# Seven low-ranked experts of a mixture-of-experts block as three joined units

### What is the reference?

```python
h = patches @ w.T + b                      # 32 x 64 tokens, 192 features; class token in front
h = h + attention(layernorm(h))            # 12 heads, rotary, sinks, rezero
xt = layernorm(h).reshape(-1, 192)
scores = softmax(xt @ gate_w.T)            # 32 experts
topk_w, topk_idx = top_k(scores, 2)
topk_w = topk_w / (topk_w.sum(-1) + 1e-20)
a = gelu(xt @ W1[e] + b1[e])               # 192 -> 512
a = gelu(a @ W2[e] + b2[e])                # 512 -> 512
z = a @ W3[e] + b3[e]                      # 512 -> 64
y = z @ Wl[e] + bl[e]                      # 64 -> 192
h = h + sum over the two experts of topk_w * y
```

### What does the change do?

The widths of ranks 25 to 28 become 64 and of ranks 29 to 31 become 32. These seven are taken in three units (three experts of 32 tokens; two of 64; two of 64) that run inside the positions of ranks 3, 6 and 9 and the ones after them. In a unit the tokens are stationary and the weights move: each member writes its own PSUM partitions, 512 columns wide; the bias is a broadcast tensor that VectorE adds, one GELU covers the unit, and four transposes bring the result back for the next layer. A fifth weight slot lies over tensors that the embedding and attention stages use. GpSimd's wait for the padding moves from ahead of the pipeline to the first scatter, in step 6. Some semaphores are merged.

```diff
@@ -35,7 +35,7 @@
 SLOTS = SPARE1 + P
 RESULTS = NT * P * 2
 
-WIDTHS = (344, 328, 304, 256, 216, 216, 192, 184, 176, 168, 160, 144, 136) + (P,) * 19
+WIDTHS = (344, 328, 304, 256, 216, 216, 192, 184, 176, 168, 160, 144, 136) + (P,) * 12 + (64,) * 4 + (32,) * 3
 WMAX = max(WIDTHS)
 PARTS = -(-WMAX // P)
 FILLED = PARTS * P
@@ -44,7 +44,25 @@
 LOOP_START, LOOP_TURNS = 8, 2
 LOOP_END = LOOP_START + 4 * LOOP_TURNS
 OUT_GROUPS = [(1, 5), (5, 9), (9, 13), (13, 15), (15, 17)]
-RING = 4
+RING = 5
+SPARE_SLOT = 3
+SINGLES = 25
+JOINT = (((29, 0, 32), (30, 32, 32), (31, 64, 32)), ((25, 0, 64), (26, 64, 64)), ((27, 0, 64), (28, 64, 64)))
+JOINT_AT = (3, 6, 9)
+UNITS = []
+for _k in range(SINGLES):
+    UNITS.append((_k,))
+    if _k in JOINT_AT:
+        UNITS.append(tuple(m[0] for m in JOINT[JOINT_AT.index(_k)]))
+ORDER = [k for u in UNITS for k in u]
+TURN = {k: i for i, k in enumerate(ORDER)}
+UNIT = {k: i for i, u in enumerate(UNITS) for k in u}
+JOINED = [m[0] for g in JOINT for m in g]
+LINKS = 15
 
 
 C_ID, C_TRI, C_ROPE_C, C_ROPE_S = 0, P, 2 * P, 2 * P + 2 * HD
...
@@ -121,12 +139,13 @@
         arena = sb("arena", [P, 8 * DP])
         scratch = arena[:, 0:2 * DP]
         tokw = scratch[0:HALF, :].rearrange("p (c n) -> p c n", c=2)
-        tokwT = sb("tokwT", [P, GROUPS, D])
+        early = sb("early", [P, 3840])
+        tokwT = early[:, 0:GROUPS * D].rearrange("p (g n) -> p g n", g=GROUPS)
         tokb = sb("tokb", [P, D])
         scalec = sb("scalec", [HALF, 2])
         biasc = sb("biasc", [HALF, 2])
-        wa = sb("wa", [HALF + 1, 2, 3 * D])
-        was = sb("was", [HALF + 1, 2, 3 * D])
+        wa = early[0:HALF + 1, 1536:1536 + 6 * D].rearrange("p (c n) -> p c n", c=2)
+        was = early[0:HALF + 1, 1536 + 6 * D:1536 + 12 * D].rearrange("p (c n) -> p c n", c=2)
         wp = sb("wp", [HALF + 1, 2, D])
...
@@ -234,12 +253,24 @@
         packed_i = sb("packed_i", [1, EXPERTS], i32)
         tiles_i = sb("tiles_i", [1, 1], i32)
 
-        W1 = [sb(f"W1_{i}", [HALF, 2, HID]) for i in range(RING)]
-        W2 = [sb(f"W2_{i}", [P, 4, HID]) for i in range(RING)]
-        blocks = [W2[RING - 1][:, 2 * i:2 * i + 2, :].rearrange("p a (j n) -> p (a j) n", j=4) for i in range(2)]
-        W3 = [sb(f"W3_{i}", [P, 4, BOT]) for i in range(RING)]
-        WL = [sb(f"WL_{i}", [P, D]) for i in range(RING)]
+        W1 = [sb(f"W1_{i}", [HALF, 2, HID]) for i in range(RING - 1)]
+        W1.append(early[0:HALF, 0:2 * HID].rearrange("p (c n) -> p c n", c=2))
+        W2 = [sb(f"W2_{i}", [P, 4, HID]) for i in range(RING - 1)]
+        W2.append(early[:, 2 * HID:6 * HID].rearrange("p (c n) -> p c n", c=4))
+        blocks = [W2[SPARE_SLOT][:, 2 * i:2 * i + 2, :].rearrange("p a (j n) -> p (a j) n", j=4) for i in range(2)]
+        W3 = [sb(f"W3_{i}", [P, 4, BOT]) for i in range(RING - 1)]
+        W3.append(early[:, 6 * HID:6 * HID + 4 * BOT].rearrange("p (c n) -> p c n", c=4))
+        WL = [sb(f"WL_{i}", [P, D]) for i in range(RING - 1)]
+        WL.append(early[:, 6 * HID + 4 * BOT:6 * HID + 4 * BOT + D])
+        b1p, b2p = probs[0][:, 0:HID], probs[1][:, 0:HID]
+        hj = pT[0][:, 0:4, :].rearrange("p c n -> p (c n)")
+        hjT = pT[1][:, 0:4, :]
+        xjT = qT[0]
+        zj = xT[0][:, 0, :]
+        xj = row[0]
         pad = sb("pad", [P, PARTS, ROW])
 
...
-                    sp.wait_ge(sem("l4"), k - RING + 1)
+                slot, chunks = i % RING, len(parts(k))
+                if i >= RING:
+                    sp.wait_ge(sem("l4"), i - RING + 1)
                 load_first(slot, e, sem(f"w1_in{slot}"))
-                if k == 0:
-                    for i in range(NT - 4, NT):
-                        scattered(sp, i, i)
+                if i == 0:
+                    for n in range(NT - 4, NT):
+                        scattered(sp, n, n)
+                if i >= 4:
+                    load_rest(slot, e, sem(f"w2_in{slot}"))
+                if k >= SINGLES:
+                    load_joined(k, e, base)
+                    return
                 if k >= 4:
-                    load_rest(slot, e, sem(f"w2_in{slot}"), sem(f"w3_in{slot}"))
                     sp.wait_ge(sem(f"sent{k % 4}"), sent(k - 4))
-                sp.dma_start(xs[k % 4][:, 0:n, :], slots[bass.ds(base, n * P), :].rearrange("(c p) d -> p c d", p=P)).then_inc(sem(f"xs_in{k % 4}"), 16)
-                if k < 4:
-                    load_rest(slot, e, sem(f"w2_in{slot}"), sem(f"w3_in{slot}"))
+                sp.dma_start(xs[k % 4][:, 0:chunks, :], slots[bass.ds(base, chunks * P), :].rearrange("(c p) d -> p c d", p=P)).then_inc(sem(f"xs_in{k % 4}"), 16)
+                if i < 4:
+                    load_rest(slot, e, sem(f"w2_in{slot}"))
 
             sp.wait_ge(sem("table"), 2)
-            for k in range(RING - 1):
-                load_expert(k)
+            for i in range(SPARE_SLOT):
+                load_expert(i)
 
             sp.wait_ge(sem("most"), 1)
 
...
@@ -502,7 +569,6 @@
                 if isinstance(k, int) and k == 5:
                     norm1_scale(1)
 
-            pool.wait_ge(sem("filled"), 16)
...
@@ -574,14 +640,32 @@
 
             overflow(pool, spare_tile)
 
-            for k in range(EXPERTS):
-                pool.wait_ge(sem("y_out"), k + 1)
-                if k:
-                    pool.wait_ge(sem(f"sent{(k - 1) % 4}"), sent(k - 1))
-                for c, rows in parts(k):
-                    pool.indirect_dma_start(
-                        out=results, out_offset=bass.IndirectOffsetOnAxis(ap=xs[k % 4][0:rows, c, D:D + 1].bitcast(u32), axis=0),
-                        in_=yb[k % 3][0:rows, c, :], in_offset=None).then_inc(sem(f"sent{k % 4}"), 16)
+            def send(src, ids, done):
+                pool.indirect_dma_start(out=results, out_offset=bass.IndirectOffsetOnAxis(ap=ids.bitcast(u32), axis=0),
+                                        in_=src, in_offset=None).then_inc(done, 16)
+            def all_gone(u):
+                k = UNITS[u][-1]
+                if k < SINGLES:
+                    pool.wait_ge(sem(f"sent{k % 4}"), sent(k))
+                else:
+                    pool.wait_ge(sem("joint_sent"), joint_sent(k))
+            for u, members in enumerate(UNITS):
+                pool.wait_ge(sem("y_out"), u + 1)
+                if u:
+                    all_gone(u - 1)
+                if len(members) == 1:
+                    k = members[0]
+                    for c, rows in parts(k):
+                        send(yb[u % 3][0:rows, c, :], xs[k % 4][0:rows, c, D:D + 1], sem(f"sent{k % 4}"))
+                else:
+                    for m, k in enumerate(members):
+                        if m:
+                            pool.wait_ge(sem("joint_sent"), joint_sent(members[m - 1]))
+                        rows = WIDTHS[k]
+                        send(yb[u % 3][0:rows, m, :], xj[m][0:rows, D:D + 1], sem("joint_sent"))
 
 
...
@@ -757,8 +841,14 @@
 
             overflow(act, spare_tile)
 
-            for k in range(EXPERTS):
+            def joint_gelu(g, n):
+                act.wait_ge(sem("joint"), link(g, n - 1))
+                rows = joint_rows(g)
+                act.activation(hj[0:rows, :], hj[0:rows, :], ACT.Gelu).then_inc(sem("joint"), 1)
+            for k in range(SINGLES):
                 W = WIDTHS[k]
+                g = joint_at(k)
                 for m in range(4):
                     act.wait_ge(sem("l1"), 4 * k + m + 1)
...
@@ -767,9 +857,13 @@
                     if m == 0 and k:
                         act.wait_ge(sem("l3"), k)
                     act.activation(h2b[:, m, 0:W], PS[:, L2_BANKS[m], 0:W], ACT.Gelu, bias=b12s[:, 4 + m, k:k + 1]).then_inc(sem("g2"), 1)
-            act.wait_ge(sem("g_w"), 6)
+                    if m == 1 and g is not None:
+                        joint_gelu(g, 5)
+                if g is not None:
+                    joint_gelu(g, 10)
+            act.wait_ge(sem("gates"), 10)
             for i, (n0, n1) in enumerate(OUT_GROUPS):
                 act.wait_ge(sem(f"res_in{i}"), 16)
                 for n in range(n0, n1):
...
@@ -1182,29 +1275,110 @@
             def layer4(k):
 
 
-                slot = k % RING
+                slot = TURN[k] % RING
                 pe.wait_ge(sem("z"), 2 * k + 2)
                 for c, rows in parts(k):
                     bank, at = (0, c * D) if c < 2 else (7, 0)
                     ins = pe.matmul(PS[0:rows, bank, at:at + D], zb[0:BOT + 1, c * P:c * P + rows], WL[slot][0:BOT + 1, :], start=True, stop=True)
                 ins.then_inc(sem("l4"), 1)
 
+            def joint_turn_rows(g, k):
+                pe.wait_ge(sem("g1"), 4 * k + 2)
+                pe.wait_ge(sem("joint_in"), joint_in(g))
+                for m, (pos, at, rows) in enumerate(JOINT[g]):
+                    for q in range(2):
+                        ins = pe.transpose(PS[0:HALF, 2, q * P + at:q * P + at + rows], xj[m][0:rows, q * HALF:(q + 1) * HALF],
```

(200 more changed lines are left out.)

57 lines of the change are left out of this document (29 added, 28 removed).

### What did one profiled run look like?

The page is one execution under the profiler, slowest core; times in us unless marked ns, Lnnn a source line. Parts: engine busy times, 40 slices in busy tenths (PEclk is TensorE's granted clock), DMA queues, the critical chain, the costliest instruction groups (busy, mean ns, idle before and its releaser), DMA issues.

```text
span 539.2 us, 11373 instructions
## 1 busy us (share of the span) xinstructions
PE 486.7 (90%) x3913; PEld 420.6 (78%) x3914; DVE 217.3 (40%) x727; ACT 230.6 (43%) x554; POOL 140.1 (26%) x260
## 2 busy tenths in 40 slices
PE   1998986999999989789999999999999999999930
PEld 1987984777788767676667899888899999999920
DVE  3534632687788788721111111121222222222217
ACT  2744633566666755112222233333444444444414
POOL 0000100257667757730022222121221111111110
PEclk9999997799999999969999999999999999999975
DMA  8833793001000000169555557668589989998528
GB/s 237 270 117 111 243 381 136 0 2 33 23 24 31 29 15 32 39 179 278 147 157 155 153 164 214 201 180 253 172 278 253 302 246 297 253 283 259 135 92 279
DMA packets 66474, 89.64 MB, mean 166 GB/s; under 512 B 21750, under 2 KB 35936, under 8 KB 66422
## 3 DMA queue, kind: packets, MB, share of 16 engines
q1 hardware_dynamic: 61652, 80.23, 49.9%
q0 software_dynamic: 3792, 7.42, 4.0%
q10 hardware_dynamic: 978, 1.33, 0.9%
HBM read 70.41 MB, written 18.55 MB: 165 GB/s over the span
## 4 chain that ended last, share of the span: by engine, by line
PE 78%; DMA 10%; issue 4%; DVE 3%; POOL 3%; ACT 1%; ACTq 0%; POOLq 0%; SPq 0%; DVEq 0%
PE PS L1170 28%; PE PS L1160 14%; DMA slots<-pad 5%; PE PS L786 5%; PE PS L832 4%; PE PS L1179 4%; PE PS L1189 3%; PE PS L961 3%; PE PS L789 2%; PE PS L1149 2%; PE PS L820 2%; PE PS L977 2%; PE PS L897 2%; PE PS L930 2%; PE PS L916 1%
## 5 line engine op out<-in xcount | busy, mean ns | idle before, releaser
L1170 PE MATMUL PS<-arena,W 128*128 128x128 f32 (+12 forms) x1024 | 163.6, 308 | 0.0
L1170 PEld LDWEIGHTS PS<-arena,W 128*128 128x128 f32 x1024 | 140.1, 191 | 17.3 <-issue 9.6
L769 ACT ACTIVATE arena<-PS,b12s 128x128 f32<-128x128 f32 (+12 forms) x128 | 50.9, 397 | 149.3 <-PE PS L1170 149.3
L582 POOL DMA_INDIRECT results<-arena x48 | 45.8, 954 | 239.8 <-DVE arena L1651 128.5
L1160 PE MATMUL PS<-arena,W 96*128 96x128 f32 (+12 forms) x512 | 78.0, 305 | 0.0
L1160 PEld LDWEIGHTS PS<-arena,W 96*128 96x128 f32 x512 | 69.9, 192 | 4.8 <-issue 0.4
L764 ACT ACTIVATE arena<-PS,b12s 128x128 f32<-128x128 f32 (+12 forms) x128 | 50.8, 397 | 27.5 <-PE PS L1160 20.3
L1642 DVE COPY arena<-PS 64x128 f32<-64x128 f32 (+12 forms) x32 | 10.6, 331 | 112.6 <-PE PS L1179 112.6
L832 PE MATMUL PS<-tokwT,arena 128*128 128x192 f32 x256 | 44.3, 327 | 0.9 <-issue 0.5
L832 PEld LDWEIGHTS PS<-tokwT,arena 128*128 128x128 f32 x256 | 41.2, 190 | 1.4 <-issue 0.8
L1651 DVE COPY arena<-PS 128x192 f32<-128x192 f32 (+1 forms) x32 | 14.0, 439 | 67.1 <-PE PS L1189 67.1
(11 more groups left out here) (258 smaller groups left out, 695.3 us busy)
## 6 DMA issues: line engine op xcount, KB each, us to landing
W<-in_L_ffn_W_dram SPq DMA_DIRECT2D x32, 1024.0 KB, 7.3
W<-in_L_ffn_W_dram SPq DMA_DIRECT2D x32, 384.0 KB, 4.1
slots<-pad SPq DMA_DIRECT2D x1, 9312.0 KB, 29.6
arena<-in_x_dram SPq DMA_DIRECT2D x16, 512.0 KB, 4.7
W<-in_L_ffn_W_dram SPq DMA_DIRECT2D x32, 128.0 KB
W<-results SPq DMA_DIRECT2D x3, 768.0 KB, 6.1
arena<-slots SPq DMA_DIRECT2D x10, 194.0 KB, 2.5
arena<-slots SPq DMA_DIRECT2D x19, 97.0 KB, 5.0
```

The costliest lines, as they stand in the source:

```text
L582: pool.indirect_dma_start(out=results, out_offset=bass.IndirectOffsetOnAxis(ap=xs[k % 4][0:rows, c, D:D + 1].bitcast(u32), axis=0), in_=yb ...
L769: act.activation(h2b[:, m, 0:W], PS[:, L2_BANKS[m], 0:W], ACT.Gelu, bias=b12s[:, 4 + m, k:k + 1]).then_inc(sem("g2"), 1)
L1170: ins = pe.matmul(PS[:, L2_BANKS[m], 0:W], W2[slot][:, q, m * P:(m + 1) * P], h1b[:, q, 0:W], start=(q == 0), stop=(q == 3))
```

### How fast was the old version?

| | before |
|---|---|
| time, median of 3 | 542.26 us |
| profiled execution, its time | 542.17 us |
| its span | 539.2 us |
| TensorE matmul busy | 486.7 us (90%), 3913 records |
| VectorE, ScalarE, GpSimd busy | 217.3, 230.6, 140.1 us |
| DMA moved | 89.64 MB, mean 166 GB/s |
| chain that ended last | TensorE 78%, DMA 10% (the padding 5%) |

### Did it help?

Change in run time: +3.9%.

| | before | after |
|---|---|---|
| time, median | 542.08 us (4 runs, 540.98 to 546.45) | 565.96 us (4 runs, 560.63 to 569.73) |
| ratio | | 1.0386, 95% interval 1.0322 to 1.0449 |
| profiled execution, time and span | 542.17, 539.2 us | 568.56, 566.8 us |
| mean granted clock | 0.957 | 0.924 |
| TensorE records | 3913 | 3685 |

A forecast was written before the change was run, and what follows sets the result against it. The prediction took TensorE to bound the expert stage: 47.7 us removed less 34 us for units nets 14 us; with 2.4 us from the padding's wait and perhaps 1 or 2 us by clock, about 18 us saved: 524 us, 8 in 10 between 515 and 534.

The forecast's parts named there:

- TensorE bounds the stage; seven narrow experts are worth 47.7 us, and the units cost 34 us: Expert stage: TensorE is the limit; removing seven 128-wide experts takes 47.7 us off, three units add 34 us, stalls included.
- Alternating output partitions hide a third: Units' joined matmuls: overlap of about a third across output partitions; two 512-column records take perhaps 0.5 us, not 0.88 us.
- 1 us of stalls a unit, for the chain through VectorE and ScalarE: In each unit: TensorE stalls 1 us for the chain through VectorE and ScalarE, counted within the units' 34 us.
- The wide positions around the units have room for their weights: Wide experts around the units: the units' weight loads fit there; no time was added for them.
- The padding's wait gives 2.4 us, and 1 or 2 us by the clock: GpSimd's first rotary sum: starts 2.4 us earlier; a shorter TensorE gap may return 1 or 2 us more by clock.
- The rival named for the other side: Narrow experts: tokens exceed the width, overflow runs extra tiles; without joined overlap too, near 550 us; slower by over 1%: 0.04.

### Why was the prediction wrong?

**The main cause.** In the changed kernel TensorE stood 38.8 us for small transfers: 19.6 us for the bias rows of two units and 19.2 us for token rows. They were late because they came in order on SyncE's queue, behind waits of SyncE (19.7 us for the unit before to be scattered, 20.2 us for scatters of earlier experts, 69.5 us for a free weight slot) and behind 1.5 MB of weights each. Three edits that change only the tiles, the wait for the unit's scatters and the order of these transfers, none of the sums and none of the bytes, took most of it back, step by step:

| kernel | median, us | ratio to before | profiled span, us | TensorE waiting for transfers, us |
|---|---|---|---|---|
| the change | 565.96 | 1.0386 | 566.8 | 38.8 |
| + no wait for the unit's scatters | 555.32 | 1.0228 | 554.6 | 26.2 |
| + rows and biases ahead of the same expert's weights | 545.86 | 1.0043 | 543.9 | 21.2 |
| + a unit's rows and biases together, up to two loads earlier | 538.85 | 0.9946 | 533.4 | 12.4 |

(3.8 of the last 12.4 us have no releaser in the profile and are counted here.) The waits fall by 26.4 us, the medians by 27.1 us, the ratios by 24 us (0.044 of 541 us), and the spans of the profiled executions, one of the longest of the first kernel and the shortest of the last, by 33.4 us; 90.22 MB are moved by the first kernel of the table as by the last. The change without its units, 32 single experts with the fifth slot and the later wait for the padding, took 536.78 us, so the loss came with the units. The clock takes a part too: after a gap of 6.42 us eight matmul records took 3.67 us, where they took 1.92 us after a gap of 0.62 us. What that cost in all wasn't measured apart from the waits.

**"TensorE bounds the stage; seven narrow experts are worth 47.7 us, and the units cost 34 us."** Right in kind, and in size somewhere up to it. The 47.7 us are slightly high: an expert has 60 records, not 62 (32, 16, 8, 2 and 2 by line), and the rows of successive experts are turned at 461.13, 467.81 and 474.50 us, so seven are 46.8 us. The units' records are busy for at most 28.7 us in the kernel after (its groups added up), where 31 us were forecast. The count of records agrees: 3913 less 420 plus 192 for the units is 3685. The change without its units has a span of 538.5 us with 3.4 us of such waits, the last kernel of the table 533.4 us with 12.4 us. Without the waits that is 535.1 against 521.0 us: 14 us saved, as forecast. But that sets the longest execution of the one beside the shortest of the other; by the medians, 536.78 and 538.85 us, the same sum gives 7 us. TensorE's busy time is 12.8 us less in the last kernel than without the units (472.0 and 484.8 us), and was 9.6 us less in the kernel after than before (477.1 and 486.7 us), each with records at the lower clock in it.

**"Alternating output partitions hide a third."** Too low. In units of two, the 16 second-layer records of 512 columns take 3.58 us, where 0.44 us each make 7.0 us: half is hidden. The line is from the chain of the kernel after:

```profile
424.49 3.58 PE PS L1323 x16
```

The third was read off layer three, whose records are only 128 columns long.

**"1 us of stalls a unit, for the chain through VectorE and ScalarE."** For that chain it holds: waits for the two come to 1.8 us in the whole stage, and 1.3 us of them were there before. But it was the only stall in the sum.

**"The wide positions around the units have room for their weights."** This is the step that failed: it put late loads at nothing in the sum, and the runs show 38.8 us of waiting for small transfers in their place. It was a claim on bytes and took the place of a look at the queue. At the first gaps there was room: at 300 to 320 us DMA was busy for a share of 0.25 while TensorE idled, since SyncE stood for a free weight slot, 22.2 us at once. A unit holds three or two of the five slots, and SyncE's waits for a slot went from 18.6 us before to 69.5 us. When slots come free, the loads come in a burst and DMA does fill: with rows and biases ahead of the same expert's weights its share is 1.07, that is all of it, at 380 to 400 us, where TensorE works 13.80 us. So it was not the sum of the bytes, but when and in which order they go out. The diff had much of it: a unit's loads sit behind a wait for scatters on the one queue that also loads the next experts. The trace before had more: SyncE already waited 80.6 us for scatters there, 22 times, though never at TensorE's expense. What was missing was the time at which each small transfer could be issued, set beside the time at which TensorE asks for it.

**"The padding's wait gives 2.4 us, and 1 or 2 us by the clock."** It came too high: the first rotary sum began 1.4 us earlier (85.64 for 87.04 us) and the first expert's rows were turned 1.5 us earlier (238.56 for 240.06 us). A part was misread: the sum's inputs are two records that start at 84.28 us and take 0.61 us, so they were ready at 84.89 us and not at 84.6 us. In the kernel after they were ready 0.60 us later, and the sum starts 0.15 us behind them. With the fifth slot, and without the units, the time fell by 4 us.

**The rival named for the other side,** tokens beyond the narrow widths, wasn't it: the gaps have other releasers, and the 3685 records leave none for extra tiles. A late load was not among the rivals at all.

What stays open is the 12.4 us that the last kernel still waits. With 4.7 MB less to load, and the kernel otherwise as in the third row of the table, it took 544.57 us, 1 us less by the medians and 5 us by the ratios, so bytes may have a part. A sixth slot, and scatters that need not wait for one another, weren't tried; so the share of the slots is read from SyncE's waits and not shown by a run. Nor was it tried to let TensorE wait for a unit's token rows alone: its wait there counts the bias rows too, which only VectorE adds.

### What carries over to other kernels?

Joining small pieces of work takes away time in which the others' transfers were hidden and adds transfers of its own; before counting the gain, write down for each small transfer what stands ahead of it on its queue, waits included, and when its reader comes. A reused index or row tile can tie a load to the completion of a scatter, which here took 5.91 to 7.17 us behind the first two units while weights were moving. Pieces that are joined also hold their weight slots together, and the loads behind them wait and then bunch. Put small, early-needed rows ahead of large weights: two such edits gave 16.5 us here (medians of 555.32 and 538.85 us) with the same bytes.

### What did the hardware show beyond what was expected?

- Matmuls of three members into three different groups of 32 output partitions run side by side. In the timeline of the kernel after, a new set of three 512-column records starts every 0.43 us. One alone would take about 0.44 us, estimated from the 0.165 us of a 192-column record:

```profile
313.47 0.59 PE L1323 MATMUL PS<-early,pT 128*32 128x512 f32 x1
313.47 0.59 PE L1323 MATMUL PS<-W,pT 128*32 128x512 f32 x2
313.90 0.59 PE L1323 MATMUL PS<-early,pT 128*32 128x512 f32 x1
313.90 0.60 PE L1323 MATMUL PS<-W,pT 128*32 128x512 f32 x2
```

The Trainium skill, in "TensorEngine Tiling (Array Packing)", section "Key Properties", says that different tiles can load weights and multiply in parallel; for the multiplying the trace agrees.

- A scatter of a few rows takes longer to land with weights moving. The members of the first two units took 6.76, 5.95 and 5.91 us so, and 2.04 and 2.96 us when SyncE had issued nothing for 7 us. That the loads in flight are the reason is read from these five and not tested. The last two are in the chain of the kernel after:

```profile
393.00 5.91 DMA results<-arena,row
...
399.17 2.96 DMA results<-arena,row
```
